# Three PSUM places for turned key and value weights, first weight loads from ScalarE's queue, edge units dealt anew

**Profiler page.** How to read it: one execution, slowest core, us unless ns; L and a number is a source line. 1 busy time by engine, 2 the same in 40 slices (tenths; PEclk the granted TensorE clock), 3 DMA queues, 4 the chain that set the end, 5 groups by cost and what they waited for, 6 DMA issues and landing times. The chain is left out here.

```text
span 3193.8 us, 41034 instructions
## 1 busy us (share of the span) xinstructions
PE 3063.2 (96%) x14012; PEld 2515.7 (79%) x14012; DVE 2610.0 (82%) x4488; ACT 1166.0 (37%) x1498; POOL 853.4 (27%) x737
## 2 busy tenths in 40 slices
PE   7999999988999999799988999999999999999998
PEld 6888888866888888577766888888788788878886
DVE  5577777766777777656989999999999997788886
ACT  2111111122111111112346556556656654466554
POOL 1256555554666665321410000000000000000000
PEclk9999999989999999899999999999999999999999
DMA  8933323253434444544644445345345424233331
GB/s 298 384 84 66 64 58 65 52 126 81 94 78 98 83 97 85 140 97 120 179 139 126 118 127 141 97 123 161 95 115 141 131 74 123 73 91 97 101 110 53
DMA packets 176080, 365.82 MB, mean 115 GB/s; under 512 B 79184, under 2 KB 80456, under 8 KB 175958
## 3 DMA queue, kind: packets, MB, share of 16 engines
q1 hardware_dynamic: 95702, 282.72, 30.4%
q0 software_dynamic: 74624, 64.77, 10.8%
q10 hardware_dynamic: 5632, 16.78, 1.5%
HBM read 273.33 MB, written 90.81 MB: 114 GB/s over the span
## 5 line engine op out<-in xcount | busy, mean ns | idle before, releaser
L1560 PE MATMUL G_acc<-values,whole_plain 125*125 125x257 f32 x5000 | 1107.3, 383 | 43.9 <-DVE whole_plain L1504 28.9
L1560 PEld LDWEIGHTS G_acc<-values,whole_plain 125*125 125x125 f32 x5000 | 937.8, 189 | 203.0 <-DVE whole_plain L1504 38.9
L369 POOL DMA_INDIRECT counts<-E_twins_now,E_cells_now x392 | 665.1, 1697 | 281.3 <-DMA counts<-E_twins_now,E_cells_now 140.3
L1399 ACT ACTIVATE whole_plain<-whole_plain,G_asrc_slope 125x750 f32<-125x750 f32 (+1 forms) x400 | 377.6, 946 | 413.8 <-DVE whole_plain L1491 412.9
L1491 DVE SCALAR_TENSOR_TENSOR whole_plain<-whole_plain,G_asrc_most 125x750 f32<-125x750 f32 (+1 forms) x400 | 409.6, 1024 | 28.5 <-PE G_acc L1560 27.4
L1028 DVE SCALAR_TENSOR_TENSOR N_least<-xT_plain,asrc_all,N_least 125x750 f32<-125x750 bf16 (+1 forms) x336 | 337.6, 1009 | 0.0
L1370 POOL DMA_DIRECT2D gat<-xT_plain x100 | 53.6, 536 | 920.7 <-ACT xT_plain L1415 920.7
L262 PE MATMUL V_v_ps<-whole,xT_space 128*125 128x512 f32 x1200 | 284.1, 398 | 14.7 <-PEq L800 9.8
L262 PE MATMUL Q_q_ps<-whole,xT_space 128*125 128x512 f32 x1200 | 287.3, 398 | 9.2 <-DVE xT_space L290 9.2
L262 PE MATMUL Q_mix_ps<-Q_mixer,xT_space 128*125 128x512 f32 x1200 | 287.0, 399 | 5.5 <-DVE xT_space L290 5.5
L262 PE MATMUL K_k_ps<-whole,xT_space 128*125 128x512 f32 x1200 | 287.3, 398 | 3.2 <-PEq L487 3.2
(11 more groups left out here) (190 smaller groups left out, 3185.5 us busy)
## 6 DMA issues: line engine op xcount, KB each, us to landing
whole_plain<-counts SPq DMA_DIRECT2D x222, 328.1 KB
counts<-K_zeros POOLq DMA_DIRECT2D x50, 763.5 KB, 9.2
whole_plain<-counts SPq DMA_DIRECT2D x74, 382.8 KB
xT_whole<-xnT SPq DMA_DIRECT2D x50, 500.0 KB
E_row<-edge_keys SPq DMA_DIRECT2D x25, 512.0 KB
xnT<-xT_whole SPq DMA_DIRECT2D x25, 500.0 KB
V_xT_other<-xnT SPq DMA_DIRECT2D x25, 500.0 KB
gat<-xT_plain POOLq DMA_DIRECT2D x100, 125.0 KB, 2.3
```

The costliest lines, as they stand in the source:

```text
L369: nc.gpsimd.indirect_dma_start(out=counts_cells, out_offset=bass.IndirectOffsetOnAxis(ap=self.cells_now[:, slot, c:c + 1], axis=0), in_=se ...
L1399: nc.scalar.activation(here, here, ACT.Exp, bias=asrc_slope[:, u % H, j:j + 1]).then_inc(exp_ready, 1)
L1560: m = nc.tensor.matmul(acc[0:T, t, 0:CW], weight[:, k % RING, t * T:(t + 1) * T], values[:, u % H, j, :], start=(j == 0), stop=(j == NT - 1))
```

**Old kernel.**

- median time: 3195.21 us
- profiled execution: time, span: 3195.72, 3193.8 us
- TensorE busy: 3063.2 us, 96%
- VectorE, ScalarE, GpSimd busy: 82%, 37%, 27%
- mean granted TensorE clock: 0.985
- block of key and value weights: from 0 to about 45 us
- block of output and query weights: about 680 to 729 us
- end of the query stage, start of graph values: 1341 us
- the last unit's preparation on VectorE: 1318.70 to 1324.94 us

**Reference program.**

```python
xn = layernorm(x)
# graph attention, 4 heads of 256; edges src -> dst and a loop at each node
xp = (xn @ W).reshape(N, 4, 256)
e  = leaky_relu(a_src[src] + a_dst[dst]);  alpha = softmax of e over the edges of each dst
gnn = relu(segment_sum(xp[src] * alpha, dst) + bias)
# linear attention, 16 heads of 64
Q, K, V = elu(xn@Wq.T + bq) + 1, elu(xn@Wk.T + bk) + 1, xn@Wv.T + bv
mix = (Q (K^T V) / (Q . sum(K) + 1e-6)) @ Wo.T + bo
x = x + gnn + mix
# feed-forward 1024 -> 512 -> 1024, piecewise linear GELU in fixed point
out = x + ffn(layernorm(x))
```

**Modification.**

`SplitWeights` gets a number of places in PSUM; the key and value weights use three, the query weights two as before. Room for the third comes from turning the edge keys into the tile `tr` of the first rows (which then has to wait until they are copied). The first five weight loads are issued by ScalarE's queue as its first instructions, no longer by SyncE behind the edges and the rows. Edge units are prepared from the second tile on, 24 in the key stage; none in the block of query weights and none in the last query tile. Batches are dealt 45, 3, 50 and none to graph values.

```diff
-BATCHES_K, BATCHES_P, BATCHES_Q = 42, 4, 48
-SKIP, UNITS_K, UNITS_P = 3, 22, 1
+BATCHES_K, BATCHES_P, BATCHES_Q = 45, 3, 50
+SKIP, UNITS_K = 1, 24
...
-    def __init__(self, nc, st, tag, todo, ident, raw):
+    def __init__(self, nc, st, tag, todo, ident, raw, places=2):
...
-        self.tr = ps("tr", [128, 2, KB, 128])
+        self.tr, self.places = ps("tr", [128, places, KB, 128]), places
...
-            if r >= 2:
-                pe.wait_ge(self.low_ready, r - 1)
-                pe.wait_ge(self.high_ready, r - 1)
+            if r >= self.places:
+                pe.wait_ge(self.low_ready, r - self.places + 1)
+                pe.wait_ge(self.high_ready, r - self.places + 1)
...
 def keys_and_values
-        ktr = pps("ktr", [128, 4, 128])
...
-        weights = SplitWeights(nc, pst, "KW", ((a["wk"], wk), (a["wv"], wv)), ident, raw)
+        weights = SplitWeights(nc, pst, "KW", ((a["wk"], wk), (a["wv"], wv)), ident, raw, places=3)
...
             def _(sp):
...
                 load_rows(sp, rows[:, 0, :], a["x"][0:T, :], x_loaded[0])
-                weights.load(sp, range(weights.ring))
...
             def _(act):
+                weights.load(act, range(weights.ring))
                 weights.take_high(act, range(EARLY))
...
                 for b in range(CB):
-                    last = nc.tensor.transpose(ktr[0:CH, b, 0:CR], key_c[:, b, :], ident[0:CR, 0:CR])
+                    last = nc.tensor.transpose(tr[0:CH, b, 0:CR], key_c[:, b, :], ident[0:CR, 0:CR])
                 last.then_inc(keys_turned, 1)
                 weights.turn(pe, range(EARLY))
                 pe.wait_ge(xn_ready, 1)
+                pe.wait_ge(keys_copied, 1)
...
 def linear_attention
             def _(act):
-                act.wait_ge(edges.cells_ready, UNITS_K + 1)
-                edges.load(act, a["keys_dram"], UNITS_K + 1)
                 weights.take_high(act, range(KB))
...
-                chain = Chain(dve, unit_link)
-                edges.prepare(dve, chain, UNITS_K)
                 weights.take_low(dve, range(KB))
...
-    FIRST = UNITS_K + UNITS_P + 1
+    FIRST = UNITS_K + 1
...
-                edges.prepare(dve, chain, g + FIRST)
+                if fixed(g, 0, NT - 2):
+                    edges.prepare(dve, chain, g + FIRST)
...
 def graph_values
-            edges.scatter(pool, a["counts_cells"], BATCHES_K + BATCHES_P + BATCHES_Q, 2 * UNITS)
```

More of the change, by code:

```diff
@@ L83 @@
 assert all((kink * 2.0 ** (BITS - math.frexp(kink)[1])).is_integer() for _, kink in CURVE)
-assert NT * T == N and NCH * CH >= E and UNITS == UNITS_K + UNITS_P + 1 + NT and UNITS_K == NT - SKIP and sum(GROUPS) == NT
+assert NT * T == N and NCH * CH >= E and UNITS == UNITS_K + 1 + NT - 1 and UNITS_K == NT - SKIP
+assert BATCHES_K + BATCHES_P + BATCHES_Q == 2 * UNITS and sum(GROUPS) == NT
 assert E + 1 < 2 ** 16 and CNT >= N * (N + 1) and N * N + BATCH * CH <= CNT < 2 ** 24 and BATCH * CH < AGAIN
@@ L417, in turn @@
             pe.wait_ge(self.raw_loaded[r % self.ring], 16 * (r // self.ring + 1))
-            if r >= 2:
-                pe.wait_ge(self.low_ready, r - 1)
-                pe.wait_ge(self.high_ready, r - 1)
+            if r >= self.places:
+                pe.wait_ge(self.low_ready, r - self.places + 1)
+                pe.wait_ge(self.high_ready, r - self.places + 1)
             for i in range(KB):
-                last = self.nc.tensor.transpose(self.tr[:, r % 2, i, :], self.raw[:, r % self.ring, i * 128:(i + 1) * 128], self.ident[:, :])
+                last = self.nc.tensor.transpose(self.tr[:, r % self.places, i, :], self.raw[:, r % self.ring, i * 128:(i + 1) * 128], self.ident[:, :])
             last.then_inc(self.turned, 1)
@@ L430, in take_high @@
             if isinstance(place, tuple):
-                self.nc.scalar.activation(place[0][:, :, o * 128:(o + 1) * 128], self.tr[:, r % 2, 0:KB // 2, :],
+                self.nc.scalar.activation(place[0][:, :, o * 128:(o + 1) * 128], self.tr[:, r % self.places, 0:KB // 2, :],
                                           ACT.Copy).then_inc(self.high_ready, 1)
             else:
-                high(self.nc, place[:, o // 4, 0, :, cols], self.tr[:, r % 2, :, :]).then_inc(self.high_ready, 1)
+                high(self.nc, place[:, o // 4, 0, :, cols], self.tr[:, r % self.places, :, :]).then_inc(self.high_ready, 1)
     def take_low(self, dve, which):
@@ L441, in take_low @@
                 dve.wait_ge(self.turned, r + 1)
-                self.nc.vector.tensor_copy(place[1][:, :, o * 128:(o + 1) * 128], self.tr[:, r % 2, KB // 2:KB, :]).then_inc(self.low_ready, 1)
+                self.nc.vector.tensor_copy(place[1][:, :, o * 128:(o + 1) * 128], self.tr[:, r % self.places, KB // 2:KB, :]).then_inc(self.low_ready, 1)
             else:
                 dve.wait_ge(self.high_ready, r + 1)
-                low(self.nc, place[:, o // 4, 1, :, cols], self.tr[:, r % 2, :, :], place[:, o // 4, 0, :, cols]).then_inc(self.low_ready, 1)
+                low(self.nc, place[:, o // 4, 1, :, cols], self.tr[:, r % self.places, :, :], place[:, o // 4, 0, :, cols]).then_inc(self.low_ready, 1)
 def keys_and_values(nc, st, a):
@@ L545, in _ @@
                 dve.wait_ge(keys_turned, 1)
-                nc.vector.tensor_copy(edges.keys[:, :].rearrange("p (b c) -> p b c", b=CB), ktr[0:CH, :, 0:CR]).then_inc(keys_copied, 1)
+                nc.vector.tensor_copy(edges.keys[:, :].rearrange("p (b c) -> p b c", b=CB), tr[0:CH, 0:CB, 0:CR]).then_inc(keys_copied, 1)
                 weights.take_low(dve, range(EARLY))
@@ L717, in linear_attention @@
         evens_placed, odds_placed = psem("evens_placed"), psem("odds_placed")
-        ks_done, ks_copied, mixed, unit_link = psem("ks_done"), psem("ks_copied"), psem("mixed"), psem("unit_link")
+        ks_done, ks_copied, mixed = psem("ks_done"), psem("ks_copied"), psem("mixed")
         mixer_high, mixer_low = psem("mixer_high"), psem("mixer_low")
@@ L819, in body @@
                     load_turned(sp, 0)
-                if fixed(g, 0, NT - 2):
+                if fixed(g, 0, NT - 3):
                     sp.wait_ge(edges.cells_ready, g + (FIRST + 1))
```

**Effect.** Change in run time: -0.16%.

The changed kernel takes 3189.47 us (median of 20 runs, 3181.07 to 3198.06), the kernel before 3194.78 us in the same comparison (20 runs): a ratio of 0.9984, 95% interval 0.9977 to 0.9991, so about 5 us faster. The forecast was 13 us.

What follows compares the result with a forecast made beforehand. TensorE, busy for 96% of the span, bounds most stages, so gains come only where it waits between them. The terms 5 + 4.5 + 3.7 = 13 us, from 3195, give 3182 us; range 3173 to 3190 us.

Steps and rivals of the forecast that it cites:

- The step that failed: First block: earlier weight loads share DMA engines with edges and first rows of x; nothing taken, 2 us given back.
- first block: Stretch after the start where weights are turned: third place about 7 us less, loads give back 2, net -5 us.
- The block of the query weights: Before the query stage: preparation ahead of ScalarE's first copy goes, later turns still wait for raw weights; net -4.5 us.
- The end of the query stage: After TensorE's last product: without a 6.2 us preparation ahead of eight splits, VectorE is ready at about 1329; -3.7 us.
- The key stage: Two more preparations, 12 us of VectorE, fall under a full TensorE: 0 us.
- a way to no gain at all: Loads delay keys and x over 5 us, TensorE stays at 1.2 GHz, GpSimd overruns query stage: 3194 us; no separate chance.

**Why the gain was less than half of the forecast.**

The forecast was 13 us less, and 5.3 us were measured. The cause that the runs show is the one part of the change that was priced too low: five weight loads, 2.62 MB, issued at 0.75 us from ScalarE's queue, delay the edges, for which VectorE waits first. This costs 4 to 6 us, about half of what the other two parts win. With these loads put back behind the edges and the rows of x, the kernel takes 3183.0 us, 10 us less than the kernel before (ratio 0.9969), where the whole change gives 0.9984.

By part, forecast and measured in timed runs: the third place in PSUM 7 and 6.4 us less; the early loads 2 and 4 to 6 us more; the new deal of edge units 4.5 + 3.7 = 8.2 and 4.9 us less. So of the 8 us that are missing the loads explain 2 to 4. Some 3 more are missing from the deal, and their cause stays open.

**The step that failed.** The forecast said of the earlier loads that they share the DMA engines with the edges and the rows of x, took nothing for what they win and gave back 2 us. The sharing was right, the size was not. The edges are 0.40 MB in pieces of 512 bytes and less, the weights' pieces have 4096 bytes, and both were in flight together. From 5 to 10 us the queue of the edges had 363 packets and that of the weights 425, but 0.24 MB against 1.55. So the edges were through at 12.56 us, in place of 4.63. VectorE's order is fixed: keys from the edges, then the normalisation of x, then the first subtraction. So the 7.9 us of delay came through as 6.4 us at the first subtraction (19.53 against 13.17). The weights that came early had nobody to take them: TensorE's order puts the turning of the keys ahead of the first turn of weights, which began at 14.07 us instead of 10.11. The forecast could have had this from the trace before: VectorE waited for the edges until 4.63 and for x until 7.19, so both stood on the path, and the weights, whose first turn began at 10.11, met a VectorE that was busy until 12.58 anyway and then waited only 0.59 us for the first subtraction. Loads that come sooner could win little there, and could lose by what they displace.

With the same five loads on the same queue, but held until the edges had landed, the kernel took 3183.9 us (0.9971), so the cost is the sharing with the edges and not the queue. The Trainium skill, "DMA: Bandwidth & Descriptors", section "Queues, rings and completion order", says that each of the 16 DMA engines serves its queues in turn and drains a whole packet of one before it goes to the next. The trace agrees, with nearly as many packets on the queue of the edges as on that of the weights (363 and 425) and a seventh to a sixth of the bytes; no run here varied the size of the pieces.

**The third place** in PSUM for turned weights came out as forecast: 7 us forecast, 6.4 us measured (0.9980) with that part alone. The subtractions follow each other at 1.17 us instead of 1.75, until the last turns wait for raw weights. The 25 us from which the forecast reckoned held a stretch at 1.2 GHz, though (granted clock 0.55 and 0.50 from 25 to 35 us). With the same first block and only the deal changed, the first product began at 43.2 us and not at 45.6; from 43.2 to the 37.5 us of the third place alone it is 5.7 us. The pair of traces before and after flatters the change there by some 2 us.

**The block of the query weights**, forecast 4.5 us less, is shorter by nearly that in the traces. A unit's preparation no longer stands ahead of ScalarE's first copy. From the first product of that block to the first query product the three kernels with the old deal take 51 to 52 us (50.9, 51.5, 51.6) and the four with the new one 47 to 48 (47.0, 48.1, 47.2, 48.0), a mean of 3.7 us less.

**The end of the query stage**, forecast 3.7 us less because a preparation no longer stands ahead of VectorE's last work, is also nearly so in the traces: the query stage is 3.4 us shorter by the same comparison (608.9, 610.2, 608.9 against 605.5, 605.5, 605.5, 607.3). GpSimd's two added batches fitted, with 10 us left.

**The sum** of the last two, 7.1 us in the traces, is more than the timed runs give for the new deal. The deal alone wins 4.9 us (0.9985); added to the other two parts of the change it wins 4.5 us (0.9984 against 0.9998), and added to the third place 3.5 us (0.9969 against 0.9980). The intervals are 3 to 5 us wide to each side, but all three lie below 7. What takes the other 2 to 3 us stays open. The key stage, where two more preparations were said to be free, is not longer in the traces with them (634.1 to 636.5 us against 635.7 to 636.9), and the stretch from graph values to the end varies between 1848.2 and 1852.8 us with either deal, too much to show it.

The forecast also named a way to no gain at all, in three parts. The first came true: the loads delayed the edges and the rows of x by 7 to 8 us, and in timed runs the first block saved nothing, as the third place and the early loads without the deal give 0.9998. The other two did not, in the profiled execution: the granted clock was 1.00 in each stretch from 20 to 40 us, and GpSimd had 10 us to spare at the end of the query stage.

**What to carry to other kernels.**

Before a load is moved ahead, ask what the DMA engines bring in at that moment and who waits for it: here two queues together moved 357 GB/s, no more than the 396 GB/s of one queue in the kernel before (10 to 15 us), and a large load that nobody could use yet delayed the small one that everybody waited for. Issuing in the order of first need avoids this (3183.0 us in place of 3189.5), and so does one wait on the small load's semaphore ahead of the large one (3183.9 us). Where a difference of some microseconds is read from one pair of traces, compare the granted clocks first: here the pair showed 14.5 us where the medians of 20 runs each showed 5.

**What the runs showed of the hardware.**

- Edges of 0.40 MB, which landed 3.9 us after their first issue when alone, took until 12.6 us beside 2.62 MB of weights on another queue, although both queues together moved 357 GB/s from 5 to 10 us. In that stretch the queue with the edges had 363 packets and 0.24 MB, the other 425 packets and 1.55 MB: the packets of small pieces were nearly as many as the large ones, so the small transfer got little of the bytes. Its last piece ended at 11.3 us, the last of the weights at 13.0.
- TensorE's turns of eight transposes took about 1.8 us at the start (three in 5.33 us from 14.07 in the changed kernel), and 1.07 us from 20.85 on, while the granted clock is given as 1.00 in the whole stretch; the records seem to begin with the first change of the clock. How long the clock is low varies between executions of one program: its mean was 0.984 to 0.989 over 20 runs. The Trainium skill, "TensorE: Matmul & The Clock Gate", Part 1, says likewise that the number of slow matmuls of one kernel varies from run to run.
